# The beginning of a fused perceiver kernel: another order and other PSUM banks

### What is the reference?

```python
def _L0_xattn_ref(hidden_states, encoder_hidden_states, attention_mask, Wq, bq, Wk, bk, Wv, bv, Wo, qn_w, kn_w):
    q = (hidden_states @ Wq + bq).reshape(b, s, NH, HD).transpose(0, 2, 1, 3)           # 16 heads of 128
    k = (encoder_hidden_states @ Wk + bk).reshape(b, se, NKV, HD).transpose(0, 2, 1, 3) # 4 heads
    v = (encoder_hidden_states @ Wv + bv).reshape(b, se, NKV, HD).transpose(0, 2, 1, 3)
    k = jnp.repeat(k, GROUPS, axis=1); v = jnp.repeat(v, GROUPS, axis=1)
    q = _rmsnorm(q, qn_w); k = _rmsnorm(k, kn_w)
    scores = jnp.einsum('bhsd,bhed->bhse', q, k) * scale + attention_mask[:, None, :, :]
    probs = jax.nn.softmax(scores.astype(jnp.float32), axis=-1)
    out = jnp.einsum('bhse,bhed->bhsd', probs, v).transpose(0, 2, 1, 3).reshape(b, s, NH * HD)
    return out @ Wo

def _L1_xattn_ref(Z, kv, decay, ...):       # a linear scan over the context, then its mean over time
    K = jax.nn.sigmoid(decay)
    ...                                     # s = K * s + x_t ; summary = mean of the states, projected

x = x + _L0_xattn_ref(_layernorm(x), ctx_2048, mask, ...)
...                                         # five more stages
```

### Which lines change?

The turn of the tokens stands ahead of key chunk 0 on PE. The first four value fills go to banks 6, 2, 3 and 4 (`MB`, `SC[2]`, `PR[0]`, `PR[1]`) and the next four all to bank 3. Query projections alternate between bank 7 and bank 4. The first query weights and bias are loaded by SP behind two context chunks, where ACT issued them before. On DVE the small operations stand ahead of the copy of the turned tokens, and the context sums of batch 0 stand around the first query bias; those of batch 1 follow score tiles 1 and 3, where they followed 4 and 6. The context splits on ACT and POOL come earlier: those of batch 1 by two queries, those of batch 0 two in the first half step and two in the second, where it was one, two and one. The semaphore waits that fit the new banks (in `key_chunk`, `value_fill`, `key_turn`, `project_query` and `turn_query`) are cut here where they only name the bank's last reader.

```diff
+        FILLS = [MB, SC[2], PR[0], PR[1]] + [PR[0]] * (NV - 4)
+        def fill_bank(f):
+            return FILLS[f] if f < NV else PR[f % 2]
+        def query_bank(u):
+            return PR[1] if u and u % 2 == 0 else PO
...
-            load_context(0)
+            load_context(0, range(0, 2))
+            load_queries(0)
+            load_context(0, range(2, NC))
...
@@ POOL
-                if u >= 4:
-                    context_low(1, u - 4)
-            half(-1, lambda: weights_low(0), lambda: context_low(0, 0))
-            half(0, splits=lambda: (context_low(0, 1), context_low(0, 2)))
-            half(1, lambda: weights_low(1), lambda: context_low(0, 3))
+                if 2 <= u < 2 + NC:
+                    context_low(1, u - 2)
+            half(-1, lambda: weights_low(0), lambda: (context_low(0, 0), context_low(0, 1)))
+            half(0, splits=lambda: (context_low(0, 2), context_low(0, 3)))
+            half(1, lambda: weights_low(1))
@@ ACT
-            act.dma_start(wq[:, :, 0:GW], a["wq"][:, :, 0:GW]).then_inc(in_wq[0], 16)
-            act.dma_start(bq[:, 0:GW], a["bq"][:, 0:GW].broadcast_to([P, GW])).then_inc(in_bq[0], 16)
...
-                                     PR[f % 2][:], ACT.Copy).then_inc(v_ready, 1)
+                                     fill_bank(f)[:], ACT.Copy).then_inc(v_ready, 1)
...
-                if 2 <= m < 2 + NC:
-                    context_high(1, m - 2)
+                if m < NC:
+                    context_high(1, m)
...
-            half(-1, lambda: weights_high(0), lambda: context_high(0, 0))
-            half(0, splits=lambda: (context_high(0, 1), context_high(0, 2)))
-            half(1, lambda: weights_high(1), lambda: context_high(0, 3))
+            half(-1, lambda: weights_high(0), lambda: (context_high(0, 0), context_high(0, 1)))
+            half(0, splits=lambda: (context_high(0, 2), context_high(0, 3)))
+            half(1, lambda: weights_high(1))
@@ DVE
-            dve.wait_ge(xT_done, 1)
-            nc.vector.tensor_copy(xnT[:].rearrange("p k n -> p (k n)"), SC[0][:]).then_inc(xT_ready, 1)
             dve.wait_ge(exp_dec, 1)
...
+            dve.wait_ge(xT_done, 1)
+            nc.vector.tensor_copy(xnT[:].rearrange("p k n -> p (k n)"), SC[0][:]).then_inc(xT_ready, 1)
             dve.wait_ge(dve_step.sem, c)
             nc.vector.tensor_tensor_scan(cdec[:, ::-1], sig[:, 2:3].broadcast_to([P, SE]),
...
+            dve.wait_ge(cdec_ready, 1)
+            context_sum(0, 0)
             query_bias(0)
-            dve.wait_ge(cdec_ready, 1)
+            context_sum(0, 1)
             query_var(0)
-            dve.wait_ge(q_scaled, 1)
-            context_sum(0, 0)
             key_sums(0, 0)
             key_sums(0, 1)
             key_vars(0, 0)
-            context_sum(0, 1)
...
-                if j in (4, 6):
-                    context_sum(1, j // 2 - 2)
...
+                if j in (1, 3):
+                    context_sum(1, j // 2)
@@ PE
-                if i % (NV // 2) < 2 and (pair or i < 2):
-                    pe.wait_ge(k_ready, NC * (0 if pair == 0 else 2 * pair + i // (NV // 2)) + f % 2 + 1)
-                else:
+                if f in (2, 3):
+                    pe.wait_ge(k_ready, f - 1)
+                elif f == 4:
+                    pe.wait_ge(v_ready, 3)
+                elif 4 < f < NV:
+                    pe.wait_ge(v_ready, f)
...
+                elif h == 0 and t == 1:
+                    pe.wait_ge(v_ready, 2)
...
-                if u:
-                    pe.wait_ge(q_biased, u)
+                if u == 2:
+                    pe.wait_ge(v_ready, 4)
+                elif u:
+                    pe.wait_ge(q_biased, max(u - 1, 1))
...
-            key_chunk(0, 0)
             transpose_xn()
+            key_chunk(0, 0)
             value_fill(0)
```

More of the change, by code:

```diff
@@ L360, in _, with load_context @@
             sp.dma_start(consts[:, 0, :], a["consts"][:, 0:P]).then_inc(in_ident, 16)
-            def load_context(b):
-                for c in range(NC):
+            def load_context(b, chunks=range(NC)):
+                for c in chunks:
                     sp.dma_start(ctxF[:, b, :, c * GW:(c + 1) * GW],
@@ L993, in query_bias @@
                     dve.wait_ge(qT_done, u - 2)
-                nc.vector.tensor_tensor(q_tok[:, u % 3, :], PO[:], bq[:, c * GW:(c + 1) * GW],
+                nc.vector.tensor_tensor(q_tok[:, u % 3, :], query_bank(u)[:], bq[:, c * GW:(c + 1) * GW],
                                         ALU.add).then_inc(q_biased, 1)
@@ L1528, in key_chunk @@
                         pe.wait_ge(in_wkv, 16)
+                    elif n == 1 and t == 1:
+                        pe.wait_ge(q_biased, NG - 1)
                     elif t < 2:
-                        pe.wait_ge(v_ready, NV + NV // 2 * max(n - 2, 0) - 1 + t)
+                        pe.wait_ge(v_ready, NV + (NV // 2 * (n - 2) - 1 + t if n > 1 else 0))
                         if n >= 2:
@@ L1565, in value_fill @@
                     pe.wait_ge(in_ctx[0][i // 2], 16)
-                if i % (NV // 2) < 2 and (pair or i < 2):
-                    pe.wait_ge(k_ready, NC * (0 if pair == 0 else 2 * pair + i // (NV // 2)) + f % 2 + 1)
-                else:
+                if f in (2, 3):
[4 more added lines that the diff above has]
+                    pe.wait_ge(v_ready, f)
+                elif f >= NV and i % (NV // 2) < 2:
+                    pe.wait_ge(k_ready, NC * (2 * pair + i // (NV // 2)) + f % 2 + 1)
+                elif f >= NV:
                     pe.wait_ge(v_ready, f - 1)
                 for j in range(2):
-                    dst = PR[f % 2][:, j * 2 * P:(j + 1) * 2 * P]
+                    dst = fill_bank(f)[:, j * 2 * P:(j + 1) * 2 * P]
                     tile = slice((2 * i + j) * P, (2 * i + j + 1) * P)
@@ L1669, in project_query @@
                 pe.wait_ge(in_wq[head_of(u)], 16)
-                if u:
-                    pe.wait_ge(q_biased, u)
+                if u == 2:
+                    pe.wait_ge(v_ready, 4)
+                elif u:
+                    pe.wait_ge(q_biased, max(u - 1, 1))
                 b, c = batch_of(u), head_of(u)
                 for k in range(KD):
-                    last = mm(PO[:], xnT[:, k, b * P:(b + 1) * P], wq[:, k, c * GW:(c + 1) * GW],
+                    last = mm(query_bank(u)[:], xnT[:, k, b * P:(b + 1) * P], wq[:, k, c * GW:(c + 1) * GW],
                               start=(k == 0), stop=(k == KD - 1))
@@ L1683, in turn_query @@
                     pe.wait_ge(k_reduced, reduced(0, 2))
+                else:
+                    pe.wait_ge(v_ready, 1)
                 for h in range(GH):
@@ L1720, in transpose_xn @@
                 transpose_tokens(SC[0])
+            transpose_xn()
             key_chunk(0, 0)
-            transpose_xn()
             value_fill(0)
```

### Where does the old version spend its time?

The page is one execution under the profiler, slowest core; times in us unless marked ns, Lnnn a source line. Parts: engine busy times, 40 slices in busy tenths (PEclk is TensorE's granted clock), DMA queues, the critical chain, the costliest instruction groups (busy, mean ns, idle before and its releaser), DMA issues.

```text
span 681.3 us, 9530 instructions
## 1 busy us (share of the span) xinstructions
PE 636.9 (93%) x3212; PEld 481.6 (71%) x3212; DVE 465.4 (68%) x859; ACT 326.0 (48%) x743; POOL 387.7 (57%) x268
## 2 busy tenths in 40 slices
PE   7898998999989999999999998898879989999997
PEld 5555555768667676766766587777646669999997
DVE  4477886988879888888989746665666745333333
ACT  2545751927538082562904433454035634565562
POOL 3556798878777777676865303351100313877872
PEclk9898998999999999999999999999899997999999
DMA  8700000000000024003300070700800100554400
GB/s 317 269 1 1 0 1 0 1 0 10 24 0 1 1 76 172 1 0 125 127 13 0 1 293 1 309 0 2 323 1 0 44 1 0 190 183 164 161 23 16
DMA packets 12521, 48.62 MB, mean 71 GB/s; under 512 B 1856, under 2 KB 2240, under 8 KB 11200
## 3 DMA queue, kind: packets, MB, share of 16 engines
q1 hardware_dynamic: 11776, 46.79, 18.4%
q10 hardware_dynamic: 704, 1.32, 0.6%
HBM read 47.84 MB, written 0.26 MB: 71 GB/s over the span
## 4 chain that ended last, share of the span: by engine, by line
PE 69%; DVE 13%; POOL 7%; ACT 5%; issue 5%; DMA 1%; SPq 0%; DVEq 0%; POOLq 0%; ACTq 0%
PE ps L1633 10%; PE ps L1906 7%; PE ps L1908 6%; PE ps L1907 6%; POOL psums L482 5%; PE ps L1899 4%; PE ps L1621 3%; PE ps L1622 3%; PE ps L1620 3%; PE ps L1674 2%; PE ps L1603 2%; PE ps L1580 2%; PE ps L1579 2%; PE ps L1581 2%; PE ps L1577 2%
## 5 line engine op out<-in xcount | busy, mean ns | idle before, releaser
L482 POOL TENSOR_TENSOR psums<-psums,S 128x512 f32<-128x512 f32 x108 | 141.0, 1306 | 14.0
L1633 PE MATMUL ps<-S,V 128*128 128x512 f32 x256 | 129.0, 593 | 0.3 <-ACT S L676 0.3
L1029 DVE SCALAR_TENSOR_TENSOR S<-ps,krstd,maskT 128x512 f32<-128x512 f32 x128 | 95.6, 748 | 37.6 <-PE ps L1622 33.4
L1620 PE MATMUL ps<-QH,KH 128*128 128x512 f32 x128 | 92.2, 720 | 1.1 <-DVE S L1029 1.0
L1055 DVE TENSOR_TENSOR S<-S,ps 128x512 f32<-128x512 f32 x128 | 79.1, 678 | 8.9 <-PE ps L1646 8.9
L676 ACT ACTIVATE S<-S 128x512 f32<-128x512 f32 x128 | 73.2, 636 | 7.0 <-DVE S L1055 7.0
L1019 DVE TENSOR_TENSOR ps<-ps,S 128x512 f32<-128x512 f32 x104 | 71.6, 688 | 0.0
L565 POOL TENSOR_TENSOR guL<-gu,guH 128x1408 fp32r<-128x1408 f32 x16 | 51.4, 3215 | 35.0 <-ACT guH L847 35.0
L1462 DVE SCALAR_TENSOR_TENSOR h<-ps,comb,sg 128x176 f32<-128x176 f32 x64 | 22.8, 397 | 64.5 <-ACT sg L893 64.4
L466 POOL TENSOR_TENSOR KL<-K,KH 128x512 fp32r<-128x512 f32 x32 | 45.0, 1405 | 31.2 <-ACT K L613 23.7
L1633 PEld LDWEIGHTS ps<-S,V 128*128 128x128 f32 x256 | 46.5, 189 | 14.6 <-issue 5.0
(11 more groups left out here) (271 smaller groups left out, 1635.2 us busy)
## 6 DMA issues: line engine op xcount, KB each, us to landing
gu<-in_gu SPq DMA_DIRECT2D x16, 704.0 KB, 5.0
dn<-in_down SPq DMA_DIRECT2D x12, 384.0 KB, 3.1
ctxF<-in_ctxT SPq DMA_DIRECT2D x8, 512.0 KB, 11.9
wo<-in_wo SPq DMA_DIRECT2D x2, 2048.0 KB, 12.8
w<-in_w SPq DMA_DIRECT2D x1, 2560.0 KB, 8.6
d<-in_d SPq DMA_DIRECT2D x1, 2304.0 KB, 15.0
wsw<-in_wsw SPq DMA_DIRECT2D x1, 2048.0 KB, 7.5
w<-in_w SPq DMA_DIRECT2D x1, 2048.0 KB, 7.9
```

Source lines behind the costliest of these rows:

```text
L482: nc.gpsimd.tensor_tensor(psums[n % 2][:], S[:, 0, :] if j == 1 else psums[n % 2][:], S[:, j, :], ALU.add).then_inc(psum_step, 1)
L1029: nc.vector.scalar_tensor_tensor(out=S[:, j, :].rearrange("p (h q) -> p h q", h=GH), in0=SC[j % 3][:].rearrange("p (h q) -> p h q", h=GH), ...
L1620: mm(SC[j % 3][:], KH[:, keys], QH[:], start=True, stop=False)
L1633: last = mm(PO[:], V[n // 2 % 2][:, j, n % 2, :], S[:, j, :], start=(j == 0), stop=(j == NT - 1))
```

### How long did it take before?

| | |
|---|---|
| median of 3 executions | 683.79 us (682.82 to 684.99) |
| the profiled execution's own time | 683.11 us |
| its span in the profile | 681.3 us |
| mean granted PE clock | 0.982 of full speed |
| PE busy | 636.9 us (93%) |
| DVE busy | 465.4 us (68%) |
| POOL busy | 387.7 us (57%) |
| ACT busy | 326.0 us (48%) |

### What was expected?

Where the change acts, TensorE was taken to set the end, with its idle time and the slow clock behind it to win. 683.8 - 4.5 - 3.5 + 1 = about 677 us, 8 in 10 between 672 and 682.

### What happened to the run time?

The edit saved 1.1% of the run time.

| | before | after |
|---|---|---|
| median | 683.31 us (682.74 to 684.99) | 674.74 us (673.21 to 675.64) |
| ratio to before | | 0.9889, 95% interval 0.9849 to 0.9929 |
| span of the profiled execution | 681.3 us | 673.6 us |
| mean granted PE clock | 0.982 | 0.987 |
| first score matmul | 35.21 us | 29.89 us |

The kernel after is faster by 8.6 us in the medians and by 7.7 us in the two spans. All of it is there when step 0 ends: the lead is 5.3 us at the first score, 8.1 us at the first turn of the maxima and still 7.9 us at the last one.

The account below looks back on a forecast made before the run.

Parts of the forecast that it names:

- 4.5 us ahead of the first scores: Ahead of the first scores: fills with banks of their own need not wait; up to 6.1 us, counted as 4.5 us.
- 3.5 us in their loop: Loop of the first scores: two banks remove most of the projections' waits for VectorE; 3.5 us of 5 counted.
- 1 us given back on GpSimd: At 112 us, where sums on GpSimd hold TensorE 3.1 us: one more context split right behind them costs 1 us.
- this wait as its largest: Before the first scores: TensorE idles 3.8 us for ScalarE to copy key chunks 0 and 1 out of the fills' banks.
- The slow clock behind the wait: Value fill 1, behind the second wait: eight matmuls at the lower clock, 3.68 us against 1.89; 1.8 us to win.
- The next wait: Ahead of the first scores: ScalarE squares the query before copying key chunk 1, so that chunk's turn waits; no size given.
- The strongest way to the slower side: Context sums hold ScalarE's key copies, earlier splits delay GpSimd's low parts: 8 us and 2 more lost, 686 us; slower 0.09.

### Why was the prediction right, and which of its terms were off?

The forecast was 677 us (672 to 682) from 683.8, by 4.5 us ahead of the first scores, 3.5 us in their loop, and 1 us given back on GpSimd. The medians fell from 683.3 to 674.7 us, and the trace shows 5.3, 2.8 and none given back. The 0.8 us that the first term lacked and the 0.7 us that the second had too much cancel, and that is luck.

**The main cause is the banks of the first value fills.** Before, fills 0 and 1 went to the banks of key chunks 0 and 1, and TensorE waited 3.8 us until ScalarE had copied these out; with only the fills' banks changed the kernel took 0.9933 of the time before (0.9901 to 0.9966), and its first scores came 3.9 us sooner. With only the fills' banks put back into the finished kernel the first scores came 6.6 us later (36.48 against 29.89 us), and the time was 0.9989 of before (0.9964 to 1.0013). The forecast named this wait as its largest, and the runs bear it out from both sides.

**The slow clock behind the wait came back as forecast.** Fill 1 took 3.68 us after the second wait for ScalarE, of 2.17 us, at a granted clock of 0.53 (0.94 over the whole stretch ahead of the scores); now it takes 1.89 us and the stretch stands at 1.00. The two durations are as the clock's two levels, 1.2 and 2.4 GHz. The Trainium skill, TensorE: Matmul & The Clock Gate, section "What's actually happening", names these two levels; the trace agrees, with 3.68 against 1.89 us for the same eight matmuls.

**Ahead of the scores the term was 4.5 us and measured 5.3.** The next wait was named rightly: the turn of key chunk 1 now waits 1.68 us for ScalarE, which squares the query at 17.56 us before it copies key chunk 1. The wait ends only with the copy behind that one, of fill 1, as the fill's new bank also takes the turn: the new banks cost part of it. What the sum lacked, by the traces, was a gain from the order of the context sums. In the kernel before the key norms on GpSimd ran together with a context sum on VectorE and took 3.78 us, and the low part of the queries behind them ended at 35.11 us, just ahead of the first score at 35.21:

```profile
28.87 3.78 POOL L444 TENSOR_TENSOR krstd<-kvar,halfneg 128x8 f32<-128x8 f32 x1 [7.08 <-DVE kvar L1012]
...
33.84 1.27 POOL L460 TENSOR_TENSOR QL<-QF,QH 128x512 fp32r<-128x512 f32 x1
```

With only the fills' banks changed the two still met: the norms took 3.78 us, where they took 1.63 without a sum beside them, the low part came late, and TensorE idled 2.04 us ahead of the first score. In the new order the two do not meet, and the norms take 1.64 us. With the whole order ahead of the scores put back the norms took 3.78 us again, and the first score came 1.18 us later, counted from the first key chunk. The lead of 5.32 us is 3.49 us from the fills' banks, 1.17 us from this order and 0.66 us from a first key chunk that starts sooner, in single traces: in the four kernels with the old loads that start varies from 7.55 to 8.94 us. The Trainium skill, SBUF — State Buffer, section "Who interferes with whom", says that a VectorE instruction with two inputs in SBUF contends with a GpSimd instruction that reads SBUF, and that the ports they share are an exclusive lock. The trace agrees: 3.78 us is near the 2.29 us of the sum and the 1.63 us of the norms one after the other (3.92).

**In the loop the term was 3.5 us and measured 2.8, and its cause was only in part the one named.** The forecast took it from two banks for the query projections. With one bank put back into the finished kernel the loop grew by 1.5 us only; and with both bank parts in the old order the loop was as long as with the fills' banks alone (39.91 against 39.99 us), because TensorE then waited 2.56 us for GpSimd and ran slowly behind that. The other 1.3 us fit the slow clock of one projection (3.63 us instead of 1.9, at a granted clock of 0.53), behind a wait of 2.02 us that came from a context sum ahead of the query bias on VectorE, in the kernel before:

```profile
53.01 2.28 DVE L1090 CUSTOM_DVE_ANT_0 cprod<-ctxF,cdec 128x2048 f32<-128x2048 f32 x1
...
56.55 0.68 DVE L994 TENSOR_TENSOR q_tok<-ps,bq 128x512 f32<-128x512 f32 x1
```

With the sums moved that wait was shorter even with one bank: its longest was 1.3 us, and no projection ran slowly. No run moved the sums alone, so this share is read from the traces and not shown by itself. And with two banks the turned queries wait for GpSimd, 2.5 us in all, where they waited 0.5 us before; the forecast missed this new wait.

**The 1 us given back on GpSimd did not come.** TensorE's wait for the sums is 3.07 us before and after, and the lead grew from 8.13 to 8.33 us by the next turn of the maxima before it settled at 7.9. The extra split, of 2.4 us, stands behind the sums, where in the kernel before GpSimd idled 0.57 and 2.22 us ahead of its next low parts. The strongest way to the slower side, context sums holding ScalarE and splits delaying the low parts, was there only as the 1.68 us wait.

The earlier splits and sums in the loop, tried by putting them back, brought 0.27 us at the first turn of the maxima (0.6 us counted from the first score) and nothing that the time shows (0.9889, 0.9824 to 0.9955). The parts do not add: the fills' banks are worth 4.65 us alone and 6.58 us on top of all the rest, and the traces show why: with the old banks kept, the new order brings TensorE to fill 1 0.6 us sooner but has ScalarE copy key chunk 1 out 1.4 us later, so that the wait there grows from 2.2 to 4.2 us. How the earlier turn, the earlier loads and the order of the context sums ahead of the scores share their gain was not tried singly.

### What carries over to other kernels?

When an engine waits for a buffer and not for data, give the buffer first, and then read what releases the engine next: here the bank wait hid a wait for GpSimd, and moving other work ahead while the old banks stayed left 1.6 of the 8.1 us at the first turn of the maxima and no gain that the time shows. Price a wait with the slow matmuls behind it, but count those as likely and not as certain. Look for a VectorE instruction with two SBUF inputs beside GpSimd work on the critical path; moving it cost nothing here and was part of an order worth 1.2 us.

### What was not expected of the hardware?

The same schedule can meet either clock level. In the fifth stage, long after anything the change touches, TensorE idles 1.39 and 0.78 us around a short turn. In the kernel after the four matmuls behind these gaps took 3.50 us; in the kernel with only the loop's order back, with gaps of the same length, they took 1.98 us. The granted clock in the 4 us around the gaps (from 477.4 and from 477.5 us) was 0.70 in the first and 1.00 in the second. The timelines of PE, first of the kernel after, then of the other:

```profile
477.92 0.66 PE L1914 MATMUL ps<-consts,xn 128*128 128x128 f32 x4 [1.39 <-DVE xn L1329]
479.37 3.50 PE L1921 MATMUL ps<-wkv,xnT 128*128 128x512 f32 x4 [0.78 <-DVE xnT L1324]
```

```profile
478.06 0.66 PE L1914 MATMUL ps<-consts,xn 128*128 128x128 f32 x4 [1.39 <-DVE xn L1329]
479.50 1.98 PE L1921 MATMUL ps<-wkv,xnT 128*128 128x512 f32 x4 [0.78 <-DVE xnT L1324]
```

In all eight traces the time from the last turn of the maxima to the end takes one of two values: 318.6 to 318.7 us in two (the fills' banks alone, and the loop's order back) and 322.0 to 322.2 us in the other six. These 3.4 us are part of why one kernel's executions spread over several microseconds (the kernel before, 677.2 to 685.3 us in one session), and why changes of this size are better read at a fixed point of the trace. What decides between the levels no run here shows. The waits of 2.53 us (full clock behind it) and 2.56 us (lower clock) ahead of the same key chunk say that the length of the gap alone does not.
